# Loads moved to ScalarE's queue, an earlier row store in four copies, and new orders of work

### What does this kernel compute?

```python
# layer 0, per batch entry: c = 128 channels, n = m = 256 positions, d = 16
q = einsum('bcn,dc->bnd', x, Wq) + bq
k = einsum('bcn,dc->bdn', context, Wk) + bk[:, None]
v = einsum('bcn,dc->bdn', context, Wv) + bv[:, None]
x = einsum('bcm,bnm->bcn', v, softmax(q @ k)) + x

# two cross attention layers: D 256, 16 heads of 128, 128 query and 128 context rows
for l in (1, 2):
    h = layer_norm(x, ln_scale[l], ln_offset[l])
    qh, kh, vh = h @ wq[l] + bq[l], context @ wk[l] + bk[l], context @ wv[l] + bv[l]
    kh, vh = append(kh, bias_k[l]), append(vh, bias_v[l])     # a 129th key and value
    x = x + softmax(qh @ kh.T / sqrt(128)) @ vh @ wo[l] + bo[l]

x = x + gelu(layer_norm(x) @ w_fc1 + b_fc1) @ w_fc2 + b_fc2   # F = 1024
```

### Which lines change?

- The loads of the context and of x are issued by ScalarE at its start, in place of an 8 KB load into a tile `touch`; SyncE's list begins with `l0w`, `rows`, `first`.
- `store_rows` stands behind the second key piece in SyncE's list (before: behind the third and the parameters), row 0 ahead of the query and value pieces that follow the first value piece. GpSimd subtracts the rows as its first step; both splits of the first key piece go to VectorE.
- The rows are stored in 4 copies (before 16), and a row is read back with the copies as the inner index of the partitions.
- Spaces between the weight tiles, and so their addresses, differ.
- The lists of all engines are new up to about the seventh unit of the first layer, and the same behind it.

```diff
-COPIES = 16
+COPIES = 4
...
-APART = 48
+GS_AT = 80
...
-        fill 6, context, l0_keys, fill 4, l0_values, l0_queries 0, l0_queries 1, k 0, l0_scores 0, l0_scores
-        1, k 1, k 2, k 3, l0_transposes 0, l0_transposes 1, k 4, l0_out 0, l0_out 1, k 5, k 6, k 7, norm_out
-        0 0, norm_out 0 1, v 0, v 1, q 0, q 1, v 2, scores 0, q 2, scores 1, q 3, v 3, k 8, scores 2,
-        transposes 0, v 4, values 0, q 4, k 9, q 5, scores 3, transposes 1, v 5, v 6, q 6, q 7, scores 4,
-        transposes 2, values 1, k 10, transposes 3, scores 5, v 7, values 2, outputs 0, outputs 1,
-        transposes 4, scores 6, values 3, v 8, v 9, transposes 5, scores 7, outputs 2, values 4, outputs 3,
...
+        fill 9, l0_keys, context, fill 4, l0_queries 0, l0_values, l0_queries 1, k 0, l0_scores 0,
+        l0_scores 1, k 1, k 2, k 3, l0_transposes 0, l0_transposes 1, k 4, l0_out 0, l0_out 1, k 5,
+        k 6, k 7, norm_out 0 0, norm_out 0 1, v 0, v 1, q 0, q 1, v 2, scores 0, q 2, scores 1, q 3,
+        v 3, k 8, scores 2, transposes 0, v 4, scores 3, k 9, q 4, transposes 1, values 0, q 5, v 5,
+        v 6, q 6, scores 4, transposes 2, q 7, k 10, values 1, transposes 3, scores 5, v 7, values
+        2, outputs 0, outputs 1, transposes 4, scores 6, values 3, v 8, v 9, transposes 5, scores 7,
+        outputs 2, values 4, outputs 3, values 5, transposes 6, k 11, values 6, transposes 7,
+        outputs 4, values 7, outputs 5, outputs 6, v 10, outputs 7, k 12, norm_out 1 0, k 13,
...
-        context, l0_keys, split_hi first 0, l0_values, l0_queries 0, l0_queries 1, split_hi first 1, k 0,
-        split_hi k 1, l0_exps 0, k 1, l0_exps 1, split_hi k 2, k 2, l0_transposes 0, split_hi k 3,
-        l0_transposes 1, k 3, k 4, split_hi v 0, k 5, k 6, split_hi q 0, k 7, norm_hi 0 0, norm_hi 0 1,
-        split_hi q 1, split_hi v 1, split_hi k 4, split_hi k 5, exps 0, split_hi v 2, exps 1, norm 0,
-        split_hi q 2, split_hi v 3, k 8, transposes 0, exps 2, norm 1, split_hi q 3, k 9, split_hi o 0,
-        split_hi k 6, exps 3, split_hi q 4, norm 2, norm 3, split_hi o 2, transposes 1, split_hi v 4,
...
+        l0_keys, context, split_hi first 0, l0_queries 0, l0_queries 1, split_hi first 1, l0_values,
+        k 0, split_hi k 1, l0_exps 0, k 1, l0_exps 1, split_hi k 2, k 2, split_hi k 3, l0_transposes
+        0, l0_transposes 1, k 3, k 4, split_hi v 0, k 5, k 6, split_hi q 0, k 7, norm_hi 0 0,
+        norm_hi 0 1, split_hi v 1, split_hi q 1, split_hi k 4, split_hi v 2, exps 0, exps 1,
+        split_hi q 2, split_hi k 5, norm 0, split_hi v 3, exps 2, k 8, transposes 0, norm 1,
+        split_hi q 3, k 9, norm 2, transposes 1, split_hi o 0, exps 3, split_hi o 2, split_hi k 6,
+        split_hi q 4, split_hi v 4, transposes 2, norm 3, exps 4, transposes 3, ctx_hi 0, ctx_hi 1,
...
-        context, l0_keys, l0_queries 0, l0_queries 1, l0_max 0, l0_max 1, split_lo k 1, l0_norm 0, l0_norm
-        1, split_lo k 2, l0_out 0, stats 0 0, l0_out 1, stats 0 1, xn 0 0, split_lo v 0, xn 0 1, norm_out 0
-        0, norm_out 0 1, v 0, norm_lo 0 0, norm_lo 0 1, v 1, q 0, q 1, split_lo q 1, max 0, v 2, q 2, max 1,
-        q 3, recip 0, split_lo v 2, v 3, split_lo q 2, max 2, recip 1, split_lo v 3, v 4, q 4, values 0, q
...
+        l0_keys, context, split_lo first 0, l0_queries 0, l0_queries 1, split_lo first 1, l0_max 0,
+        l0_max 1, split_lo k 1, l0_norm 0, l0_norm 1, split_lo k 2, l0_out 0, l0_out 1, stats 0 0,
+        stats 0 1, xn 0 0, xn 0 1, split_lo v 0, norm_out 0 0, norm_out 0 1, v 0, norm_lo 0 0,
+        norm_lo 0 1, v 1, q 0, q 1, max 0, v 2, max 1, q 2, recip 0, q 3, split_lo k 4, split_lo v
+        2, v 3, max 2, v 4, recip 1, recip 2, split_lo q 2, q 4, max 3, q 5, v 5, values 0, v 6, q
+        6, max 4, recip 3, q 7, values 1, max 5, ctx_lo 0, recip 4, ctx_lo 1, recip 5, split_lo v 4,
...
-        split_lo first 0, rows, split_lo first 1, bq, split_lo k 3, rstd 0 0, rstd 0 1, split_lo q 0,
-        split_lo v 1, key_column 0, key_column 1, key_column 2, split_lo k 5, key_column 3, key_column 4,
-        split_lo k 4, key_column 5, key_column 6, split_lo q 3, split_lo o 0, split_lo k 6, split_lo o 1,
-        residual_bias 0 0, residual_bias 0 1, split_lo q 5, split_lo o 3, split_lo v 5, split_lo k 7,
...
+        rows, split_lo k 3, key_column 0, bq, key_column 1, rstd 0 0, rstd 0 1, split_lo q 0,
+        split_lo v 1, key_column 2, key_column 3, split_lo q 1, key_column 4, key_column 5, split_lo
+        k 5, key_column 6, split_lo v 3, split_lo q 3, split_lo o 0, split_lo o 2, split_lo k 6,
+        split_lo o 1, residual_bias 0 0, residual_bias 0 1, split_lo q 5, split_lo o 3, split_lo v
...
-        ctx, l0w, first, x, rows, load k 0, load k 1, load k 2, prm, store_rows, load k 3, load v 0, load q
-        0, load v 1, row 0, load q 1, load k 4, load k 5, row 1, load v 2, load q 2, load q 3, load v 3, row
-        2, load k 6, load o 0, load v 4, load q 4, row 3, load o 2, load o 3, load v 5, load o 1, load q 5,
...
+        l0w, rows, first, load k 0, load k 1, store_rows, prm, load k 2, load k 3, load v 0, row 0,
+        load q 0, load v 1, load k 4, load q 1, load v 2, row 1, load k 5, load q 2, load q 3, load
+        v 3, row 2, load k 6, load o 0, load v 4, load q 4, row 3, load o 2, load o 3, load v 5,
...
-            if kind == "v":
-                sb("space_before_wv", [P, 2 * APART])
+            if kind == "o":
+                sb("space_before_wo", [P, 96])
             W[kind] = hi_lo(f"w{kind}", [P, n, PIECE])
         bvd = sb("bv_less_bias_v", [P, ROWS, HG * K])
         bq_scaled = sb("bq_scaled", [P, SETS, HG])
+        sb("space_before_ctxT", [P, 48])
         bvd_dram = nc.dram_tensor("bv_less_bias_v_rows", (COPIES, SETS, HG * K), f32).ap()
-        touch = sb("touch", [P, 16])
-        sb("space_before_ctxT", [P, 32])
...
-        gs = [t.rearrange("p n f -> p (n f)")[:, APART:APART + B * F].rearrange("p (b f) -> p b f", b=B) for t in W["k"]]
+        gs = [t.rearrange("p n f -> p (n f)")[:, GS_AT:GS_AT + B * F].rearrange("p (b f) -> p b f", b=B) for t in W["k"]]
...
-                    if step == "ctx":
-                        sp.dma_start(cin[:, :, :], ctx_in.rearrange("b p d -> p b d")).then_inc(in_loaded["ctx"], 16)
                     if step == "l0w":
                         sp.dma_start(l0w_sb[:, :], l0w).then_inc(in_loaded["l0w"], 16)
-                    if step == "x":
-                        sp.dma_start(x[:, :, :], x_in.rearrange("b p d -> p b d")).then_inc(in_loaded["x"], 16)
...
-                        sp.dma_start(bvd[:, n % ROWS, :], bvd_dram[:, n, :].unsqueeze(1).to_broadcast([COPIES, P // COPIES, HG * K])).then_inc(row_loaded[n % ROWS], 16)
+                        sp.dma_start(bvd[:, n % ROWS, :], bvd_dram[:, n, :].unsqueeze(0).to_broadcast([P // COPIES, COPIES, HG * K])).then_inc(row_loaded[n % ROWS], 16)
...
-                act.dma_start(touch[:, :], w_all[1, 0, :, 0:16]).then_inc(touched, 16)
+                act.dma_start(cin[:, :, :], ctx_in.rearrange("b p d -> p b d")).then_inc(in_loaded["ctx"], 16)
+                act.dma_start(x[:, :, :], x_in.rearrange("b p d -> p b d")).then_inc(in_loaded["x"], 16)
...
```

More of the change, by code:

```diff
@@ L81 @@
-        transposes 4, scores 6, values 3, v 8, v 9, transposes 5, scores 7, outputs 2, values 4, outputs 3,
[L82 to L89, removed]
-    "scalar": """
-        context, l0_keys, split_hi first 0, l0_values, l0_queries 0, l0_queries 1, split_hi first 1, k 0,
-        split_hi k 1, l0_exps 0, k 1, l0_exps 1, split_hi k 2, k 2, l0_transposes 0, split_hi k 3,
-        l0_transposes 1, k 3, k 4, split_hi v 0, k 5, k 6, split_hi q 0, k 7, norm_hi 0 0, norm_hi 0 1,
-        split_hi q 1, split_hi v 1, split_hi k 4, split_hi k 5, exps 0, split_hi v 2, exps 1, norm 0,
-        split_hi q 2, split_hi v 3, k 8, transposes 0, exps 2, norm 1, split_hi q 3, k 9, split_hi o 0,
-        split_hi k 6, exps 3, split_hi q 4, norm 2, norm 3, split_hi o 2, transposes 1, split_hi v 4,
[L97 to L106, removed]
@@ L107 @@
-    "vector": """
-        context, l0_keys, l0_queries 0, l0_queries 1, l0_max 0, l0_max 1, split_lo k 1, l0_norm 0, l0_norm
-        1, split_lo k 2, l0_out 0, stats 0 0, l0_out 1, stats 0 1, xn 0 0, split_lo v 0, xn 0 1, norm_out 0
-        0, norm_out 0 1, v 0, norm_lo 0 0, norm_lo 0 1, v 1, q 0, q 1, split_lo q 1, max 0, v 2, q 2, max 1,
-        q 3, recip 0, split_lo v 2, v 3, split_lo q 2, max 2, recip 1, split_lo v 3, v 4, q 4, values 0, q
[L112 to L122, removed]
@@ L123 @@
-    "gpsimd": """
-        split_lo first 0, rows, split_lo first 1, bq, split_lo k 3, rstd 0 0, rstd 0 1, split_lo q 0,
-        split_lo v 1, key_column 0, key_column 1, key_column 2, split_lo k 5, key_column 3, key_column 4,
-        split_lo k 4, key_column 5, key_column 6, split_lo q 3, split_lo o 0, split_lo k 6, split_lo o 1,
-        residual_bias 0 0, residual_bias 0 1, split_lo q 5, split_lo o 3, split_lo v 5, split_lo k 7,
```

(63 more changed lines are left out.)

### What does the profiler show before the change?

The page is one execution under the profiler, slowest core; times in us unless marked ns, Lnnn a source line. Parts: engine busy times, 40 slices in busy tenths (PEclk is TensorE's granted clock), DMA queues, the critical chain, the costliest instruction groups (busy, mean ns, idle before and its releaser), DMA issues.

```text
span 158.1 us, 3316 instructions; the slowest of 8 cores (155.7 to 158.1 us)
## 1 busy us (share of the span) xinstructions
PE 151.1 (96%) x1174; PEld 143.3 (91%) x1174; DVE 102.3 (65%) x199; ACT 115.3 (73%) x314; POOL 66.6 (42%) x54
## 2 busy tenths in 40 slices
PE   7979979979999999999999999999999999999993
PEld 6669969859999899999999999999999999999992
DVE  0228588767785466946867773469755656776991
ACT  3369586838898998999984075989989898644440
POOL 1063073499100980087991315880600067021900
PEclk9999999999999999999999999999999999999999
DMA  3596799999796168995048400028400001500001
GB/s 104 116 361 126 214 269 272 301 327 269 176 350 179 34 235 109 345 328 183 11 137 298 156 0 4 0 59 339 139 0 0 6 2 37 228 0 4 0 0 66
DMA packets 8167, 22.88 MB, mean 145 GB/s; under 512 B 976, under 2 KB 2512, under 8 KB 8024
## 3 DMA queue, kind: packets, MB, share of 16 engines
q1 hardware_dynamic: 8008, 22.67, 47.0%
q10 hardware_dynamic: 144, 0.01, 0.1%
HBM read 22.15 MB, written 0.52 MB: 143 GB/s over the span
## 4 chain that ended last, share of the span: by engine, by line
PE 76%; DMA 15%; POOL 4%; ACT 1%; issue 1%; SPq 1%; DVE 0%
PE bank L433 19%; PE bank L586 14%; PE bank L421 11%; DMA raw<-w_all 11%; PE bank L552 9%; PE bank L576 9%; PE bank L563 5%; PE bank L613 5%; DMA bv_less_bias_v_rows<-v 4%; PE bank L621 4%; POOL wv_lo L297 1%; POOL kT L378 1%; POOL wk_lo L297 1%; POOL v L385 1%; ACT wv_hi L649 1%
## 5 line engine op out<-in xcount | busy, mean ns | idle before, releaser
L297 POOL TENSOR_TENSOR wo_lo<-raw,wo_hi 128x1024 fp32r<-128x1024 f32 x6 | 14.8, 2466 | 28.4 <-ACT wo_hi L649 28.4
L703 ACT ACTIVATE prob<-bank,nmax 128x129 f32<-128x129 f32 x64 | 22.7, 376 | 4.8 <-DVE nmax L838 4.5
L297 POOL TENSOR_TENSOR wk_lo<-raw,wk_hi 128x1024 fp32r<-128x1024 f32 (+1 forms) x7 | 14.5, 2065 | 14.7 <-ACT wk_hi L649 14.7
L710 ACT ACTIVATE prob<-prob,rinv 128x128 f32<-128x128 f32 x64 | 20.1, 412 | 0.6 <-DVE rinv L845 0.6
L830 DVE SCALAR_TENSOR_TENSOR qT<-bank,bq_scaled 128x512 f32<-128x512 f32 x16 | 11.0, 691 | 11.1 <-PE bank L433 11.1
L297 POOL TENSOR_TENSOR wv_lo<-raw,wv_hi 128x1024 fp32r<-128x1024 f32 x6 | 14.8, 2473 | 7.6 <-ACT wv_hi L649 7.6
L552 PE MATMUL bank<-kT,qT 128*128 128x129 f32 x128 | 17.0, 276 | 0.6 <-POOL kT L378 0.6
L838 DVE TENSOR_REDUCE nmax<-bank 128x2 f32<-128x258 f32 x32 | 12.9, 423 | 7.0 <-PE bank L552 6.7
L576 PE MATMUL bank<-pT,v 128*128 128x128 f32 x128 | 16.9, 274 | 0.0
L552 PEld LDWEIGHTS bank<-kT,qT 128*128 128x128 f32 x128 | 15.6, 191 | 1.0 <-issue 1.0
L576 PEld LDWEIGHTS bank<-pT,v 128*128 128x128 f32 x128 | 15.8, 191 | 0.3
(11 more groups left out here) (103 smaller groups left out, 376.8 us busy)
## 6 DMA issues: line engine op xcount, KB each, us to landing
raw<-w_all SPq DMA_DIRECT2D x33, 512.0 KB, 6.4
bv_less_bias_v<-bv_less_bias_v_rows SPq DMA_DIRECT2D x8, 256.0 KB, 7.5
v<-fc_in SPq DMA_DIRECT2D x1, 1024.0 KB, 4.7
raw<-w_all SPq DMA_DIRECT2D x2, 256.0 KB, 6.6
bo_rows<-bo_all SPq DMA_DIRECT2D x1, 384.0 KB, 7.7
cin<-ctx_in SPq DMA_DIRECT2D x1, 256.0 KB, 3.5
x<-x_in SPq DMA_DIRECT2D x1, 256.0 KB, 6.9
bv_less_bias_v_rows<-v SPq DMA_DIRECT2D x1, 256.0 KB
```

The costliest lines, as they stand in the source:

```text
L297: eng.tensor_tensor(w_lo, src, w_hi.bitcast(f32), ALU.subtract).then_inc(lo_count((kind, n))[0], 1)
L703: last = act.activation(prob[:, u % 2, h, :], score_ps[half][:, j * TS:(j + 1) * TS], ACT.Exp, bias=nmax[:, u % 2, half, j:j + 1], accum_o ...
L710: last = act.activation(prob[:, u % 2, h, 0:P], prob[:, u % 2, h, 0:P], ACT.Copy, scale=rinv[:, u % 2, h:h + 1])
```

### How long did it take before?

| what | value |
| --- | --- |
| time, median of 3 runs | 159.75 us (159.61 to 160.27) |
| the profiled execution, its own time | 159.92 us |
| its span, slowest core (all: 155.7 to 158.1) | 158.1 us |
| TensorE busy | 151.1 us (96%) |
| ScalarE, VectorE, GpSimd busy | 115.3, 102.3, 66.6 us |
| bytes moved by DMA | 22.88 MB, mean 145 GB/s |

### What was expected?

The prediction took TensorE to bound the kernel, with 2.77 us of early idle time to win. Terms of 0.3, 0.8 and 0.3 us summed to 1.4 us, so 159.75 would become 158.4 us, range 156.9 to 160.2 us.

### Faster or slower?

The edit cost 1.7% of the run time.

The changed kernel takes 162.26 us (median of 4 executions, 162.09 to 163.31) against 159.68 us for the kernel before on the same chip (159.41 to 160.27). The ratio is 1.0171, with a 95% interval from 1.0138 to 1.0203: it is slower by 1.7%. In some executions the cores of one die run at a lower granted clock and the time is some per cent longer; the ratios here leave such executions out.

A forecast was written before the change was run, and what follows sets the result against it.

The forecast's parts named there:

- TensorE is the bound where it runs full, and time is to be had only where it is idle: 60 to 80 and 100 to 120 us: TensorE fully busy, products unchanged; gains only from idle time, ceiling 2.77 us.
- The three waits of TensorE in the first 36 us: First 36 us: waits of 1.00, 1.15 and 0.62 us, expected to give back 0.3, 0.8 and 0.3 us.
- The first half piece would land later: First key product: its half piece now has x and rows ahead, so only 0.3 us of x's 1.00 us returns.
- The store might hold up the third key piece: SyncE's queue: rows landing past 8 us delay that piece some 4 us, giving 160.7 us; slower by over 0.5%: chance 0.14.
- With the row store early the stream of loads has no gap: SyncE's early loads: the stop at the store moves early, splits come earlier, giving 0.3 us of the 0.62 us wait.
- nothing behind 36 us takes the gain back as long as loads keep up: Behind 36 us: the whole 1.4 us gain was to be kept, with no loss counted there.
- A stall of TensorE costs its own length: TensorE's early waits: each was priced by its length alone, together 2.77 us, with no term for the clock.

### Why was the prediction wrong?

The prediction said 158.4 us, faster, from 159.75 us; it measured 162.26 against 159.68 us, ratio 1.0171.

The main cause is two places in the new lists behind 40 us, which tie norms and slot releases to one late load, that of the output piece o 2. On ScalarE its split heads a block of four (3.8 us) ahead of the transposes of the third unit and the norm of the fourth; TensorE, which arrives 2.2 us earlier than before, stands idle for that norm for 0.59 to 3.59 us by core, and on the five cores with 2.28 us or more its clock is granted at 1.2 GHz afterwards, worth 0.8 to 1.5 us more. On GpSimd the split of o 2 stands ahead of that of the key piece k 6 and holds back the slot which the load of o 1 needs, to 61.77 us. In the changed kernel itself this second place shows as a stall of only 0.37 us on the slowest core; it takes over when the first is mended. With o 2 last in ScalarE's block and behind k 6 on GpSimd, and nothing else changed, the kernel took 0.9867 (0.9811 to 0.9924) of the time before.

Step by step:

- TensorE is the bound where it runs full, and time is to be had only where it is idle: right. The stretch from 100 to 120 us is busy for 20.00 us in both kernels.
- The three waits of TensorE in the first 36 us (for x, for an evacuation of the first attention layer, for a key column) give 1.4 us of 2.77 us: right in kind, too small in size. All three waits went on the slowest core, and the first scores of the main layers start 2.2 us earlier in the median of the cores. The sum had been read from one core, on which the wait for x was 1.00 us, the shortest of the seven cores that had one; the longest was 2.49 us. With the new transfers and the old lists the first scores came 1.3 us earlier, and the kernel took 0.9907 (0.9874 to 0.9941) of the time before.
- The first half piece would land later, since x and the rows are ahead of it: right. It landed 7.44 us after its issue instead of 6.77 us, and on two cores TensorE waits for it, 0.60 and 0.73 us.
- The store might hold up the third key piece: it did not come to that. The store is issued at 6.10 us and the next pieces from 6.83 us, and TensorE's only wait in that stretch on the slowest core is 0.25 us.
- With the row store early the stream of loads has no gap, and nothing behind 36 us takes the gain back as long as loads keep up: this is the step that failed. The sum had no term for the new lists behind 36 us. The stream has a gap: SyncE issues nothing from 31.4 to 38.8 us on the slowest core, as VectorE's new list frees the slot of the key piece k 4 only at 38.77 us, and the load of k 6 goes out at 38.80 us where it went at 34.71 us. The load of o 2 is issued at 44.43 us, right behind VectorE's low split of q 2 (44.28 us before), although TensorE is early, and lands at 54.6 us in the median of the cores, 3.5 us later than before. ScalarE reached the split of o 2 at 56.37 us before, when it was loaded, and reaches it at 50 us now.
- A stall of TensorE costs its own length, by which every wait in the sum was priced: not all. What the clock costs afterwards is added, and the price jumps: after stalls of 2.14 and 2.28 us two cores took 7.05 and 8.29 us for the same work, from the transposes of the fourth unit to those of the fifth.

Three suspects were cleared. With sixteen copies put back the kernel took 1.0202 of the time before, with the old addresses the stall stood at the same step on every core of the profiled execution, and with all new transfers, copies and addresses but the old lists the kernel was faster (0.9907). Late loads alone are not the cause either: with both places mended the load of o 2 still landed at 52.9 to 56.2 us, and the kernel was faster. The late norm alone, put into the kernel before, measured 1.0031 (0.9996 to 1.0066) and no stall: the order hurts only a kernel that arrives earlier than its weights. ScalarE's list alone, mended by putting o 2 last of the four splits, so that the stall at the norm went on all cores but one, measured 1.0315 (1.0243 to 1.0386), as TensorE then stood idle 1.2 to 2.9 us at 82 to 88 us on five cores, for a load that the late slot of k 6 had held back in a chain.

Open: why the load of o 2 takes 8.5 to 11.5 us from its issue by core (6.1 to 9.1 us before), though five loads issued within 5.7 us, behind a gap, are a likely part; what mending GpSimd's list alone, or VectorE's, would give, which was not run; and why the kernel with ScalarE's list alone mended took longer than the changed one (1.0171).

### What carries over to other kernels?

A gain at the front of a kernel is kept only if the weight stream behind it moves up too: take the steps of the slot-freeing chain (load, high split, low split, next load) and compare their times with the new arrival of the bound engine, not with the old. In an in-order list put a step that waits for the last load to land behind those whose data are there, and keep blocks of background work out of the way of the chain that the bound engine waits for. Read a wait on all cores before pricing it, as the slowest core sets the time and its waits need not be the typical ones.

### What did the runs show of the hardware?

- A stall of TensorE of 2 to 3 us can fall on either side: with half clock behind it, or not. In the changed kernel 2.14 us left the clock at 1.000 and 2.28 us was followed by half clock. With the norm moved ahead of ScalarE's four splits all cores had a stall of 2.35 to 2.37 us, and seven of eight clocks fell while one stayed. With o 2 last of the four splits, a stall of 2.94 us at 86 us on core 2 left the clock at 1.000, and with the old addresses one of 2.67 us at transposes 3 did. In the kernel before, a wait for x of 2.13 us was followed by half clock, and one of 2.49 us was not. So the length of one stall does not decide it alone.
- The low split of a 128x1024 piece takes GpSimd 2.4 us (2.34 to 2.42 as a rule, up to 3.2) and VectorE 1.2 us. The Trainium skill ("GPSIMD Engine Reference", section "Elementwise — side-by-side cycle accounting") has a two-input add in float32 at 1.96 times VectorE's time; the rows here agree with 2.0 times. The new list gave the split of o 2 to the slower engine, in front of the one that a load waited for.
- VectorE's low part of an output (`cTs_lo`, 128x512) takes 0.69 us as a rule and up to 2.92 us. Over the traces of eight of these kernels it took over 1 us in 151 of 1024 cases, and in 146 of them a low split of GpSimd ran beside it.
- Cores that run the same program at the same time receive the same load up to 3.9 us apart (o 2 split from 52.09 us on core 4 and from 55.94 us on core 0). The slowest of eight is the metric, so a list without slack there pays for the spread.
